# Past runs streamed between the units, half of their squares on GpSimd

## What was changed

The places of the past runs in the list of units change from units 5 to 14 to: one run before the first unit, one after each of units 1 and 3, and one after each of units 4 to 12; the own slabs 3 and 4 come after units 0 and 2. Everything behind them (`AT_...`) stands two units earlier. The own slabs 0, 1, 3 and 4 use two buffers of `f_xt`, slab 2 a tile that lies in the still unused part of `f_xh`; so the two buffers of `f_xr` belong to the past runs alone and are loaded from the start. The loads of half of `f_nat` go through GpSimd's queue. GpSimd makes the second half (128x2048) of each past run's squares. The sums of |w1| (16 of 128x2048) are made by VectorE in place of ScalarE. Of the exponentials `f_q`, VectorE makes the products of four at once and ScalarE one exponential of 128x516 in place of four of 128x129. One signal for PSUM bank 5 replaces two, and VectorE's normalization is laid between other steps in another order.

```diff
-RUN_AT = (5, 6, 7, 8, 9, 9, 10, 11, 12, 13, 13, 14)
-SQ_AT = (4, 5, 6, 7, 8, 9, 9, 10, 11, 12, 13, 13)
+RUN_AT = {0: 6, 1: 3, 2: 7, 3: 4}
+RUN_AT.update({4 + j: 8 + j for j in range(9)})
+SQ_AT = {i - 1: v for i, v in RUN_AT.items() if i}
+CHUNK_AT = {i + 1: v for i, v in RUN_AT.items() if v >= NOWN}
+CHUNK_AT[0] = NOWN
+SEQ = [0, 1, 2, NOWN] + [RUN_AT[i] for i in sorted(RUN_AT)]
...
-AT_COLS = 16
+AT_COLS = 14
-AT_Q = {27 + j: (j // 2, j % 2) for j in range(8)}
+AT_Q = {25 + j: (j // 2, j % 2) for j in range(8)}
-AT_TOEP = 36
+AT_TOEP = 34
...
     def run_x(v):
         if v < NOWN:
-            h, o, w = ((sb_xt, 0, 2 * KD * TC), (sb_xr, 0, 2 * KD * 512), (sb_xr, KD * 512, 2 * KD * 512),
-                       (sb_xt, KD * TC, 2 * KD * TC), (sb_xt, 0, 2 * KD * TC))[v]
-            return h, o, w, TC
+            h, o, w, step = ((sb_xt, 0, 2 * KD * TC, TC), (sb_xt, KD * TC, 2 * KD * TC, TC),
+                             (sb_xu, 2 * TC, KD * XR // 2, XR // 2),
+                             (sb_xt, 0, 2 * KD * TC, TC), (sb_xt, KD * TC, 2 * KD * TC, TC))[v]
+            return h, o, w, TC, step
...
     def t_sqsum(e, v):
         for k in range(KD):
-            e.wait_ge(*RN_A.at("sq", v, k // 4))
+            e.wait_ge(*(RN_G.at("sq", v) if v >= NOWN and k > 3 else RN_A.at("sq", v, k // 4)))
...
         for v in range(1, 3):
             t_run(e, v)
             t_stat(e, v)
+        t_run(e, NOWN)
         t_ab(e, 1)
...
+    def v_wabs(e, c):
+        e.wait_ge(*PKLD[c % 2].at(c))
+        e.tensor_reduce(colw[:, 16 + c:17 + c], pk_of(c), axis=AXX, op=ALU.add, apply_absolute_value=True
+                        ).then_inc(*QW_V.up("absc", c))
...
+            e.tensor_tensor(q_cols(b), caps(sb_i01, 0, [[NQ, 128], [0, 4], [1, NQ]]),
+                            caps(sb_la, k, [[128, 128], [1, 4], [0, NQ]]), op=ALU.mult).then_inc(*Q_V.up(b))
...
-                for d4 in range(4):
-                    for g in range(4):
...
-                        e.activation(sb_q2.ap()[:, (n8 % 8) * NQ:(n8 % 8) * NQ + NQ], sb_i01.ap(), AF.Exp,
-                                     scale=la[:, k:k + 1]).then_inc(*Q_A.up(n8))
+                for b in range((q * 2 + h) * 4, (q * 2 + h) * 4 + 4):
+                    e.wait_ge(*Q_V.at(b))
+                    e.activation(q_cols(b), q_cols(b), AF.Exp).then_inc(*Q_A.up(b))
...
     def a_sq(e, v):
-        for half in range(2):
+        for half in range(2 if v < NOWN else 1):
...
     def gpsimd(e):
         s_xt(e, 0)
+        for ic in range(4, KD):
+            s_nat(e, ic)
+        g_stat(e, 0)
+        for v in range(NOWN, NOWN + 2):
+            g_run(e, v)
+        for n in range(1, 3):
+            g_stat(e, n)
+        g_sq(e, NOWN)
+        for v in range(NOWN + 2, NRUN):
+            if v == NOWN + 4:
+                g_stat(e, 3)
+            e.wait_ge(*RN_T.at("sq", v - 2, 1))
+            g_run(e, v)
+            g_sq(e, v - 1)
+            if v == NOWN + 4:
+                g_stat(e, 4)
+        g_sq(e, NRUN - 1)
...
+    def g_sq(e, v):
+        x = caps(sb_xr, ((v + 1) % 2) * KD * 512 + 4 * 512, [[2 * KD * 512, 128], [512, 4], [1, 512]])
+        e.wait_ge(*run_loaded(v))
+        e.wait_ge(*RN_T.at("sq", SEQ[POS[v] - 1], 1))
+        e.tensor_tensor(caps(sb_sq, 4 * 512, [[KD * 512, 128], [512, 4], [1, 512]]), x, x, op=ALU.mult
+                        ).then_inc(*RN_G.up("sq", v))
```

More of the change, by code:

```diff
@@ L52 @@
 XROW = 2 * XR
-RUN_AT = (5, 6, 7, 8, 9, 9, 10, 11, 12, 13, 13, 14)
-SQ_AT = (4, 5, 6, 7, 8, 9, 9, 10, 11, 12, 13, 13)
-def those(places, i):
-    return [NOWN + p for p, at in enumerate(places) if at == i]
-AT_SHIFT = 20
-AT_COLS = 16
[L64 to L67, removed]
-AT_Q = {27 + j: (j // 2, j % 2) for j in range(8)}
-AT_QM = {28 + j: (j // 2, j % 2) for j in range(8)}
-AT_WCT = 17
-AT_TOEP = 36
-AT_ABS = {16 + c: c for c in range(NCK)}
-AT_WSUM = 32
+RUN_AT = {0: 6, 1: 3, 2: 7, 3: 4}
[3 more added lines that the diff above has]
+CHUNK_AT[0] = NOWN
+STAT_AT = {i + 1: v for i, v in RUN_AT.items() if v < NOWN}
+SEQ = [0, 1, 2, NOWN] + [RUN_AT[i] for i in sorted(RUN_AT)]
+POS = {v: i for i, v in enumerate(SEQ)}
+AB_AT = {0: 2, 3: 3, 6: 4}
+XN_AT = {1: (2, 0), 2: (2, 1), 4: (3, 0), 5: (3, 1), 7: (4, 0), 8: (4, 1)}
+NORM_AT = {0: (2, 0), 1: (2, 1), 3: (3, 0), 4: (3, 1), 6: (4, 0), 7: (4, 1)}
+LO_AT = {2: ((2, 0),), 3: ((2, 1),), 5: ((3, 0), (3, 1)), 8: ((4, 0), (4, 1))}
+AT_OWN, AT_TURN, AT_C12 = 6, 7, 8
+BANK5 = [("stat", 1), ("stat", 2), ("chunk", NOWN)]
+for i in range(1, 14):
+    BANK5.append(("chunk", CHUNK_AT[i]) if i in CHUNK_AT else ("stat", STAT_AT[i]))
+    BANK5 += [k for at, k in ((AT_OWN, ("own",)), (AT_TURN, ("turn",)), (AT_C12, ("c12",))) if at == i]
+AT_SHIFT = 18
+AT_COLS = 14
+AT_DBC = 15
+AT_P = {16 + j: (2 * j, 2 * j + 1) for j in range(8)}
+AT_G = {17 + j: (2 * j, 2 * j + 1) for j in range(8)}
+AT_AM = 25
+AT_Q = {25 + j: (j // 2, j % 2) for j in range(8)}
+AT_QM = {26 + j: (j // 2, j % 2) for j in range(8)}
+AT_WCT = 15
+AT_TOEP = 34
+AT_ABS = {14 + c: c for c in range(NCK)}
+AT_WSUM = 30
 SPLIT_AT = {32 + j: 8 + j for j in range(8)}
@@ L240, in over @@
         return nc.alloc_sbuf_tensor_at(name, shape, dt_, offset=addr)
+    sb_xu = over("f_xu", [128, KD * XR // 2], F32, keep)
     sb_nat = over("f_nat", [128, KD * D], F32, nc.lookup_mloc(sb_xl).addr)
@@ L564, in sync @@
             e.dma_start(out=t.ap(), in_=d).then_inc(*SELLD.dma())
-        for ic in range(KD):
-            e.dma_start(out=sb_nat.ap()[:, ic * D:(ic + 1) * D], in_=d_wnat[:, ic * D:(ic + 1) * D]
-                        ).then_inc(*NATLD[ic].dma())
+        for ic in range(4):
+            s_nat(e, ic)
         s_xt(e, 1)
@@ L570, in sync @@
             s_wr(e, j)
-        for n in range(2, 4):
-            s_xt(e, n)
+        s_xt(e, 2)
         for t, d in ((sb_rev, d_rev), (sb_sh1, d_sh1), (sb_i01, d_i01), (sb_pcol, d_pcol), (sb_zc, d_zc), (sb_cw, d_cw),
@@ L581, in sync @@
         s_wr(e, 2)
-        e.wait_ge(*XN_V.at("lo", 0, 1))
-        s_xt(e, 4)
+        for n in range(3, NTC):
+            e.wait_ge(*XN_V.at("lo", n - 3, 1))
+            s_xt(e, n)
         for i, (mi, n) in enumerate(GROUPS):
@@ L779, in tensor @@
                              start=pi == 0 and k == 0, stop=pi == 2 and k == KD - 1).then_inc(*WI_T.up(i))
[L780 to L786, removed]
+            if i in AB_AT:
+                t_ab(e, AB_AT[i])
+            if i in CHUNK_AT:
+                t_chunks(e, CHUNK_AT[i])
+            if i in RUN_AT:
+                t_run(e, RUN_AT[i])
+            if i in STAT_AT:
+                t_stat(e, STAT_AT[i])
+            if i == AT_OWN:
                 t_own(e)
-            if i == 5:
+            if i == AT_TURN:
                 t_turn(e)
+            if i == AT_C12:
                 t_c12(e)
[L791 to L794, removed]
             if i == AT_SHIFT:
@@ L946, in col_first, with bank5_free @@
         return sb_first.ap()
+    def bank5_free(*key):
+        return B5_V.at(*BANK5[BANK5.index(key) - 1])
     def t_xsum(e, v, w, out, stop, key):
-        h, o, width_, n = run_x(v)
+        h, o, width_, n, step = run_x(v)
         for k in range(KD):
@@ L952, in t_xsum @@
             e.matmul(out[32 * g:32 * g + 32, 0:n], w[:, k * 32:k * 32 + 32],
-                     caps(h, o + k * n, [[width_, 128], [1, n]]), start=k < 4, stop=stop and k > 3,
+                     caps(h, o + k * step, [[width_, 128], [1, n]]), start=k < 4, stop=stop and k > 3,
                      tile_position=(0, 32 * g)).then_inc(*RN_T.up(key, v))
@@ L973, in t_run @@
             return
-        if v > 2:
-            e.wait_ge(*RN_V.at("rawt", v - 2))
+        if POS[v] > 2:
+            e.wait_ge(*RN_V.at("rawt", SEQ[POS[v] - 2]))
         e.wait_ge(*run_loaded(v))
@@ L981, in t_stat @@
         e.wait_ge(*(RN_V.at("rawt", n) if n else RN_V.at("sums")))
-        if n:
-            e.wait_ge(*(SC_V.at(n - 1) if n > 1 else SU_V.at("m")))
+        if n == 1:
+            e.wait_ge(*SU_V.at("m"))
+        elif n > 1:
+            e.wait_ge(*bank5_free("stat", n))
         for i, c, j, m in PIECES:
@@ L990, in t_own @@
         e.wait_ge(*RN_V.at("rawt", NOWN - 1))
-        e.wait_ge(*SC_V.at(NOWN - 1))
+        e.wait_ge(*bank5_free("own"))
         for j in range(NT):
@@ L998, in t_turn @@
         e.wait_ge(*CONST.end())
-        e.wait_ge(*CH_V.at("own"))
+        e.wait_ge(*B5_V.at("own"))
+        e.wait_ge(*bank5_free("turn"))
         e.matmul(ps[5][:, 0:NT * RV], sb_rev.ap(), raw[:, CPAST * RV:NC * RV], start=True, stop=True).then_inc(*CH_T.up("turn"))
     def t_c12(e):
-        e.wait_ge(*CH_V.at("turn"))
+        e.wait_ge(*bank5_free("c12"))
         for jc in range(KD):
@@ L1058, in t_q @@
                 n = (q * 2 + h) * 16 + d4 * 4 + g
-                e.wait_ge(*Q_A.at(n))
+                if g == 0:
+                    e.wait_ge(*Q_A.at(n // 4))
                 e.matmul(qbank(s)[32 * g:32 * g + 17, 0:NQ],
@@ L1199, in vector @@
         v_rawt(e, 0)
```

(103 more changed lines are left out.)

61 lines of the change are left out of this document (27 added, 34 removed).

## The program it belongs to

```python
def attn(x):                                   # x is already a layernorm of the input
    xn = layernorm(x) * ln_g + ln_b            # so the columns need two layernorms
    x_proj, z = split(xn @ W_in.T + b_in)
    B_proj = x_proj @ W_B.T * dt.mean()        # 16 channels
    A_mean = exp(t * log_A).mean over channels # kernel of a causal convolution of length 8192
    x_mean = causal_conv(B_proj, A_mean)
    y = (x_mean @ W_C.T + D_skip * x_proj) * silu(z)
    return y @ W_out.T + b_out + x

x = x + layernorm(attn(layernorm(x)))
x = x + layernorm(ffn(layernorm(x)))           # ffn: quantized linear 1024->4096, depthwise conv of 3,
                                               # silu, quantized linear 4096->1024 (scales: mean |w1|, mean |w2|)
```

## Baseline

| what | before |
|---|---|
| time, median of 3 runs | 1516.59 us |
| the profiled execution's own time | 1497.68 us |
| its span (slowest core) | 1496.1 us |
| cores' spans | 1486.4 to 1496.1 us |
| TensorE busy | 1267.2 us, 85% |
| VectorE busy | 875.3 us, 59% |
| ScalarE busy | 811.4 us, 54% |
| GpSimd busy | 304.7 us, 20% |
| HBM | 165.47 MB read, 33.26 MB written |
| past runs' loads | 12 x 2,048 KB, median 10.3 us from issue to landing |

### One profiled run, no edit

The page is one execution under the profiler, slowest core; times in us unless marked ns, Lnnn a source line. Parts: engine busy times, 40 slices in busy tenths (PEclk is TensorE's granted clock), DMA queues, the critical chain, the costliest instruction groups (busy, mean ns, idle before and its releaser), DMA issues.

```text
span 1496.1 us, 22774 instructions; the slowest of 8 cores (1486.4 to 1496.1 us)
## 1 busy us (share of the span) xinstructions
PE 1267.2 (85%) x6824; PEld 644.1 (43%) x6824; DVE 875.3 (59%) x1453; ACT 811.4 (54%) x1154; POOL 304.7 (20%) x660
## 2 busy tenths in 40 slices
PE   4676898898999799999988698757878989889977
PEld 1345443476544455554444243323333334445543
DVE  1674401433014455335677587759988988888872
ACT  1452444377895344333556464459966655665651
POOL 0321000000100122211222221159921110111101
PEclk9696899878999899999999798879989999999989
DMA  8413577587525677754643433355521011011002
GB/s 245 124 59 118 180 238 233 160 230 246 174 100 122 186 235 222 202 175 153 199 142 99 141 117 112 110 183 169 159 81 57 2 50 57 29 43 57 29 35 79
DMA packets 82998, 200.22 MB, mean 134 GB/s; under 512 B 16663, under 2 KB 44615, under 8 KB 80748
## 3 DMA queue, kind: packets, MB, share of 16 engines
q0 software_dynamic: 27824, 110.74, 23.8%
q1 hardware_dynamic: 55052, 88.01, 19.4%
HBM read 165.47 MB, written 33.26 MB: 133 GB/s over the span
## 4 chain that ended last, share of the span: by engine, by line
PE 51%; DVE 24%; issue 9%; DMA 8%; ACT 6%; DVEq 1%; POOL 1%; SPq 0%; ACTq 0%; POOLq 0%
PE psum L934 10%; PE psum L915 10%; PE psum L1148 7%; PE psum L778 7%; PE psum L1117 5%; DVE b_acc L1603 4%; DVE b_h L1654 2%; PE psum L1047 2%; DVE b_hx L1592 2%; DVE b_ha L1592 2%; DVE b_ha L1595 2%; DVE b_hx L1595 2%; DVE b_ev L1587 2%; PE psum L961 2%; DMA f_xr<-x_rev_t 1%
## 5 line engine op out<-in xcount | busy, mean ns | idle before, releaser
L1117 PE MATMUL psum<-b_xq,b_w1q 128*128 128x512 f16 (+2 forms) x1024 | 208.0, 348 | 48.5 <-DVE b_ev L1587 46.7
L1117 PEld LDWEIGHTS psum<-b_xq,b_w1q 128*128 128x128 fp8e4 x1024 | 95.4, 99 | 164.1 <-issue 98.4
L1148 PE MATMUL psum<-b_w2q,b_hqx 128*128 128x512 fp8e4 x512 | 128.0, 387 | 16.2 <-ACT b_w2q L1961 8.5
L1587 DVE TENSOR_TENSOR b_ev<-psum,b_rbc 128x512 f32<-128x512 f32 (+3 forms) x160 | 93.2, 585 | 63.5 <-PE psum L1117 32.0
L1148 PE MATMUL psum<-b_w2q,b_hq 128*128 128x512 fp8e4 x512 | 124.5, 385 | 0.0
L1603 DVE TENSOR_TENSOR b_acc<-b_acc,psum 128x384 f32<-128x384 f32 (+2 forms) x155 | 88.7, 572 | 12.1 <-ACT psum L1939 11.9
L1852 ACT ACTIVATE f_sq<-f_xr 128x2048 f32<-128x2048 f32 (+1 forms) x28 | 50.5, 1852 | 60.2 <-DMA f_xr<-x_rev_t 27.8
L1148 PEld LDWEIGHTS psum<-b_w2q,b_hqx 128*128 128x128 f16 x512 | 50.2, 99 | 76.0 <-issue 23.5
L1925 ACT ACTIVATE b_ha<-b_ev,c_cw 128x384 f32<-128x384 f32 (+2 forms) x80 | 50.3, 633 | 50.8 <-DVE b_ev L1587 35.2
L1148 PEld LDWEIGHTS psum<-b_w2q,b_hq 128*128 128x128 f16 x512 | 50.5, 99 | 56.8 <-issue 3.5
L2132 POOL COPY b_cy<-b_ev 128x2 f32<-128x2 f32 x128 | 47.4, 370 | 130.3 <-DVE b_ev L1587 125.5
(11 more groups left out here) (269 smaller groups left out, 2478.1 us busy)
## 6 DMA issues: line engine op xcount, KB each, us to landing
f_xr<-x_rev_t POOLq DMA_DIRECT2D x12, 2048.0 KB, 10.3
f_pk<-w_t POOLq DMA_DIRECT2D x16, 1024.0 KB, 7.6
b_wca<-w_t POOLq DMA_DIRECT2D x32, 512.0 KB, 5.1
b_wcb<-w_t POOLq DMA_DIRECT2D x32, 512.0 KB, 5.3
b_wck<-w_t POOLq DMA_DIRECT2D x32, 512.0 KB, 4.6
s_sz<-f_o SPq DMA_DIRECT2D x40, 205.0 KB, 4.4
b_gz<-s_sz SPq DMA_DIRECT2D x40, 205.0 KB, 4.6
f_lab<-s_logat SPq DMA_DIRECT2D x16, 512.0 KB, 6.3
```

Of the source, the lines that this page charges most:

```text
L1117: e.matmul(win(p, g), w1s_of(k, g) if p == 0 else w1_of(k, g), sb_xq.ap()[:, k * WX:k * WX + width(p)], start=k == 0, stop=k == KD - 1).th ...
L1148: e.matmul(ps[4 + (t % 2) * 2 + half], hq_of(t, kh), sb_w2q.ap()[:, kh * D + half * 512:kh * D + half * 512 + 512], start=kh == 0, stop=kh ...
L1587: e.tensor_tensor(ev(p, g, COLS[p] + 2 - n, n), win(p, g), sb_rbc.ap()[:, 0:n], op=ALU.mult).then_inc(*F_V.up("ev", p, g))
```

## A guess before measuring

It took the stage before gating to be bound by past runs' loads from 190 to 260 us; 17 + 6 + 6 - 4 = 25 us, plus a few from the clock, gave 1516.6 - 28 = 1488 us, range 1465 to 1512.

## Timing with the edit

Slower: a run takes 0.63% more time than it did.

The changed kernel takes 1.0063 times the time of the kernel before, with a 95% interval of 1.0043 to 1.0084: it is slower by 0.6%. The medians are 1524.04 us against 1512.24 us, of 20 runs each; the ratio leaves out the runs in which one die ran slow, so it is a little smaller than that of the medians. A saving of 28 us was forecast and a loss of about 10 us was measured.

The account below looks back on a forecast made before the run.

Parts of the forecast that it names:

- GpSimd's squares cost no time if they stay under a unit with a run, about 9 us: Stage before gating: GpSimd's half of a past run's squares, estimated at 7 us, would just fit and add nothing.
- Most of the 22.4 us: Stage before gating: TensorE's two waits on past runs' loads, 22.4 us in all, would mostly go, saving 17 us.
- at a time when DMA is 15 to 38% busy (40 to 110 us): Near the kernel's start: past runs' loads would start while DMA has room, spreading 24 MB over some 60 us more.
- The 4 us set for one more run ahead of the first unit: Prologue: one more run, its squares ahead of the second slab's coefficients, would cost 4 us.
- 6 us for ScalarE's relief: Where ScalarE is 35.88 of 40 us busy: TensorE idles about 3 us per 40; less ScalarE work returns some 6 us.
- 6 us for two more units to cover the convolution's round trip: Convolution, shifted two units forward: more units would cover the round trip of its result, saving 6 us.
- A few us from a steadier clock: No place named: a few us beyond the 25 us of the other terms, from a steadier clock.
- The way in which it could end on the other side: GpSimd's squares over 9 us, twelve runs waiting, prologue's slabs later: 36 + 15 us lost, 1540 us; slower given 0.08.

## Review

### Why the prediction was wrong

The forecast was 1488 us, 28 us less than the 1516.6 us of the three runs then known, with a range of 1465 to 1512 us; the change made the kernel slower by 0.6% (1524.04 us against 1512.24 us, 20 runs each). The direction was wrong. The sum was 17 us for loads that TensorE no longer waits for, 6 us for a relieved ScalarE, 6 us for the convolution, minus 4 us for one more run ahead of the first unit, and 3 us for a steadier clock.

**The main cause.** Without three of its parts the change is a gain, and these three cost more than the rest brings. With the past runs' squares back on ScalarE, the first loads in their old order and the sums of |w1| back on ScalarE, the kernel took 0.9886 of the time before. Each of the three alone took back 0.6 to 0.9%: the squares on GpSimd 0.87% (1.0063 to 0.9976), the sums of |w1| on VectorE 0.64% (to 0.9999), the early loads 0.61% (to 1.0002). The squares are the largest by these ratios, whose intervals reach 0.2 to 0.3% to either side.

**The step that failed first: "GpSimd's squares cost no time if they stay under a unit with a run, about 9 us".** Their length was well inside the bound: 3.6 us where 7 us was allowed for. The rule itself was wrong, in two ways. First, twelve pieces of work that fit under a unit each must also find their place in the list: the first square stood ahead of the first unit, behind GpSimd's statistics of the core's own tokens, and the first unit started at 86 us in place of 68. With that square alone on ScalarE it started at 77 us and the time was 1.0003 of before. Second, an engine's work was priced by who waits for it, and not by what it does to its neighbour. VectorE's steps with two inputs in SBUF that started while GpSimd multiplied ended only behind its product (3.2 us in place of 0.6 at one of them). With GpSimd making products that nobody reads, and ScalarE all squares, VectorE's 120 normalization steps took 87.8 us in place of 77.0, the last unit started at 476 us in place of 466, and the time went from 0.9976 to 1.0037 of before.

**"Most of the 22.4 us" of waiting for loads.** This term was sized from the lengths of two loads in the chain of waits, 9.61 and 12.83 us. A load in that chain is as long as its flight, not as long as somebody's idle time. In the same trace TensorE's products with a past run waited 5.6 us in all for their loads (7.1 us in the mean over the cores). That was what the streaming could take away there, and it did: the wait is 0.0 after on the slowest core. So 17 us stood for 6 to 7.

**The loads would run "at a time when DMA is 15 to 38% busy (40 to 110 us)".** They were issued at 36 and 37 us (medians over the cores), when slab 2 of the core's own tokens, issued at 33 us (28 before), was still on its way. Slab 2 landed at 63 us in place of 47. With the two loads held until it had landed, and all loads of `f_nat` on SyncE's queue as before, it landed at 49 us, and the time was 1.0002 of before. The 4 us set for one more run ahead of the first unit stood for 18 us. The run itself costs about what was set: with all three parts taken back the first unit started 4 us later than before (one profile each, and such starts differ by some 3 us for no reason). The other 14 us came with the early loads and the square on GpSimd.

**6 us for ScalarE's relief.** Right where it was looked for, but paid for elsewhere. Seven units of that stretch went from 66 to 58 us (by the starts, 383 to 449 us before and 391 to 449 us after, for the same places in the convolution). With the sums of |w1| back on ScalarE they took 60 us, so the sums are the smaller part of it; the rest is put down to the exponentials in groups of four, which no run took back alone. The sums of |w1| were counted as a gift of ScalarE to an engine with time to spare. But VectorE takes 2.27 us for one where ScalarE takes 1.90, and works in order: the first scan started at 315 us, where it started at 303 with the sums back on ScalarE, and the loads behind w1 came 10 us later, which gating felt. The forecast gave this no price.

**6 us for two more units to cover the convolution's round trip.** The wait was real, and it went: TensorE waited for the convolution's result for 3.6 us before and not at all after (medians over the cores). But nothing came of it. The step after which the result leaves TensorE stands two places earlier in the list, and yet it stands behind a unit that starts at 459 us, where it was 458 before, because all ahead of it was late. So two more units stand behind it, and the last unit starts 9 us later. And TensorE's next waits, for the gating products of VectorE in its first items, grew from 8.3 to 17.7 us (14.0 us with all three parts taken back). The place in a list moves nothing unless what is ahead of it is finished earlier.

**A few us from a steadier clock.** The clock was not steadier. The mean granted clock of the cores fell from between 0.921 and 0.929 to between 0.910 and 0.917, and the 960 matmuls of the units lasted 344.5 us in sum in place of 342.6 us (medians over the cores). With all three parts taken back the cores had 0.920 to 0.930 again.

**The way in which it could end on the other side** named GpSimd's squares, at over 9 us each, and 1540 us. The culprit was right in part; the mechanism (each of twelve runs waiting 3 us or more for its square) was not, as the squares took 3.6 us, and TensorE waited 12.4 us for all of them on the slowest core.

The range should have held a loss: for GpSimd's squares and VectorE's sums no row of the kernel before had a time, and a chance of 0.08 for slower was too small for a change that moves such work between four engines at once.

### What to carry to other kernels

Before moving elementwise work to GpSimd, look at what VectorE does at that time: if it reads two tiles from SBUF, each step that falls into GpSimd's work can wait until that work ends, even if nobody waits for GpSimd. Size the gain of earlier loads by the idle time that the waiting engine has in its own rows, not by the length of the loads in the chain of waits, and give early loads a start that does not fall into the flight of the data that the first work needs. Where lists are worked through in order, price each moved piece at its new place: what stands right behind it, and what it waits for itself.

### What the runs showed of the hardware

GpSimd's product of two 128x2048 float32 operands (both the same tile in SBUF) took 3.59 to 3.83 us in the changed kernel, and with 128x1792 and a bf16 output 3.16 to 3.19 us on core 3. Over all eight cores of the changed kernel, 43 VectorE steps with two large inputs in SBUF started while one ran, and every one of them ended 0.44 to 0.46 us behind it. The timelines of the slowest core of the changed kernel, GpSimd and then VectorE (start, length, engine, line, what):

```profile
203.48 3.61 POOL L2121 TENSOR_TENSOR f_sq<-f_xr 128x2048 f32<-128x2048 f32 x1
```

```profile
203.98 0.48 DVE L1484 COPY f_raw<-psum 128x306 f32<-128x306 f32 x1 [1.00 <-PE psum L1024]
204.37 3.17 DVE L1560 SCALAR_TENSOR_TENSOR f_xt<-f_xt,c_vec,f_ab 128x410 f32<-128x410 f32 x1
207.65 0.65 DVE L1562 SCALAR_TENSOR_TENSOR f_xt<-f_ab,c_vec,f_xt 128x410 f32<-128x410 f32 x1
```

The copy from PSUM runs through the square's time at its usual 0.48 us. The step after it starts at 204.37 us and ends at 207.54 us, 0.45 us behind the square's end at 207.09 us, where such a step takes 0.64 us alone. Here the square does not get longer (3.61 us, 3.59 us the shortest). It can also be the square that loses. Ten steps were under way when a square's record starts. Five of them, started 0.27 us ahead, ended after their usual 0.64 us, and these five squares took 3.83 us. The other five, started 0.22 to 0.78 us ahead, ended behind the square and lasted 4.29 to 4.84 us, at squares of 3.61 us. So one of the two waits for the other, and the start times of the records do not tell which.

The Trainium skill, SBUF — State Buffer, section "Who interferes with whom", states that a VectorE instruction with two SBUF inputs contends with a GpSimd instruction that reads SBUF, that one with at most one SBUF input (outside certain fast modes) does not, that the contention is an exclusive lock, and that the order of issue decides who is blocked. The traces agree on the stalled steps, the longer squares and the copy with its input in PSUM; on the order of issue they do not decide.

The Trainium skill, GPSIMD Engine Reference, gives in the section "Elementwise — side-by-side cycle accounting" 4497 ns for a `tensor_tensor` add of 2048 float32 elements. The product here, with one tile as both operands, took 3612 ns in the median; for this form the measured number holds, below the page's.
